# First layer of a four-layer graph network: units of one tile by two column blocks, degrees tile by tile, second layer's jobs in another order

## What was changed

A unit is now one tile by two column blocks: 128 rows of `adjT` by 1024 columns, in one contiguous piece, still 512 KB. Natural rows are asked for one tile ahead of the units that need them (before, one pair of tiles ahead), and the degree, its power, the scaled features and the bias are made for one tile at a time. The last two tiles come with blocks 0 and 1 first, then 2 and 3; all four `rows` follow the last product. The list of jobs is reordered, with eight early jobs in place of six.

```diff
+        adjT_rows = T["adjT"].rearrange("(t p) n -> t p n", p=P)
...
-        NP = NT // 2
-        pairs0 = [(m, c) for m in range(NP - 2) for c in range(NC)]
-        pairs0 += [(NP - 2, 0), (NP - 2, 1), (NP - 1, 0), (NP - 1, 1)]
-        pairs0 += [(m, c) for c in range(2, NC) for m in (NP - 2, NP - 1)]
-        last_pair = {c: max(n for n, p in enumerate(pairs0) if p[1] == c) for c in range(NC)}
+        NQ = NC // 2
+        pairs0 = [(t, q) for t in range(NT - 2) for q in range(NQ)]
+        pairs0 += [(t, q) for q in range(NQ) for t in (NT - 2, NT - 1)]
+        last_pair = {c: max(n for n, p in enumerate(pairs0) if p[1] == c // 2) for c in range(NC)}
...
-                sp.dma_start(A[:, n % SLOTS0, :, :], adj_halves[m, :, :, c * CW:c * CW + CW])\
-                    .then_inc(pair_loaded[n % SLOTS0], 16)
+                sp.dma_start(A[:, n % SLOTS0, :, :].rearrange("p a w -> p (a w)"),
+                             adjT_rows[t, :, 2 * q * CW:2 * q * CW + 2 * CW]).then_inc(pair_loaded[n % SLOTS0], 16)
...
             load_natural(0)
-            load_natural(1)
             load_x(0)
             load_pair(0)
...
             load_pair(1)
+            load_natural(1)
             load_pair(2)
+            load_pair(3)
             load_natural(2)
-            load_pair(3)
             load_natural(3)
             load_x(1)
...
+            for t in range(3, NT - 2):
+                load_natural(t + 1)
+                if t % 2:
+                    load_x((t + 1) // 2)
+                load_pair(2 * t)
+                load_pair(2 * t + 1)
+            n = 2 * NT - 4
+            load_natural(NT - 1)
+            load_pair(n)
+            load_pair(n + 1)
+            sp.dma_start(W0T, weight("W0T")).then_inc(w0_loaded, 16)
+            load_pair(n + 2)
...
+            load_pair(n + 3)
...
-            def inverse_degrees(m):
-                t = slice(2 * m, 2 * m + 2)
-                pool.wait_ge(deg_read, m + 1)
-                pool.tensor_tensor(dis[:, t], dis[:, t], mhalf[:, 0:2], ALU.pow).then_inc(dis_ready, 1)
+            def inverse_degree(t):
+                pool.wait_ge(deg_read, t + 1)
+                pool.tensor_tensor(dis[:, t:t + 1], dis[:, t:t + 1], mhalf[:, 0:1], ALU.pow).then_inc(dis_ready, 1)
...
# ACT, the end of the first layer
-            high(n + 5)
-            copy_sums(0)
-            high(n + 6)
-            copy_sums(1)
-            high(n + 7)
-            copy_sums(2)
+            high(n + 3)
+            for c in range(NC):
+                copy_sums(c)
             normalise_rows(0)
-            normalise_rows(1)
-            copy_sums(3)
             job_high(act, 0)
             job_high(act, 1)
+            normalise_rows(1)
+            job_high(act, 2)
+            job_high(act, 3)
             normalise_rows(2)
-            for n in range(2, N_EARLY):
+            for n in range(4, N_EARLY):
                 job_high(act, n)
             normalise_rows(3)
...
# PE
             product(0)
             attention_vectors()
-            product(1)
-            product(2)
             pe.wait_ge(gw_made, 1)
-            for n in range(3, last_pair[1] + 2):
+            for n in range(1, len(pairs0)):
                 product(n)
             pe.wait_ge(w0_split, 1)
-            rows(0)
-            product(last_pair[2])
-            rows(1)
-            product(last_pair[3] - 1)
-            product(last_pair[3])
-            rows(2)
+            for c in range(NC):
+                rows(c)
             prepare_job(pe, 0)
             prepare_job(pe, 1)
-            rows(3)
+            pe.wait_ge(rows_read0, 2 * TC)
             prepare_job(pe, 2)
             prepare_job(pe, 3)
             pe.wait_ge(rows_read0, 3 * TC)
-            prepare_job(pe, 4)
-            prepare_job(pe, 5)
+            for n in range(4, N_EARLY):
+                prepare_job(pe, n)
...
# DVE, middle and end
+            for t in range(3, NT - 2):
+                split(t)
+                if t % 2 == 0:
+                    sum_natural(t + 1)
+                low(2 * t)
+                offset_degree(t + 1)
+                low(2 * t + 1)
...
-            job_low(v, 0)
-            job_low(v, 1)
+            job_low(v, 2)
+            job_low(v, 3)
             take_rows(3)
             row_variances(3)
-            for n in range(2, N_EARLY):
+            for n in range(4, N_EARLY):
                 job_low(v, n)
...
-        for kind, some in (("turn", (0, 1)), ("edge", (0,)), ("turn", (2,)), ("edge", (1,)), ("turn", (3,)),
-                           ("edge", (2,)), ("support", (0, 1, 2)), ("edge", (3,)), ("support", (3,))):
+        for kind, some in (("turn", (0,)), ("edge", (0,)), ("support", (0,)), ("turn", (1,)), ("edge", (1,)),
+                           ("support", (1,)), ("turn", (2, 3)), ("edge", (2,)), ("support", (2,)),
+                           ("edge", (3,)), ("support", (3,))):
...
-        N_EARLY = 3 * DK
+        N_EARLY = 4 * DK
```

More of the change, by code:

```diff
@@ L231, in graph_kernel @@
         avec = GW[:, 2:4, :].rearrange("p a d -> p (a d)")
-        NP = NT // 2
-        pairs0 = [(m, c) for m in range(NP - 2) for c in range(NC)]
-        pairs0 += [(NP - 2, 0), (NP - 2, 1), (NP - 1, 0), (NP - 1, 1)]
-        pairs0 += [(m, c) for c in range(2, NC) for m in (NP - 2, NP - 1)]
-        last_pair = {c: max(n for n, p in enumerate(pairs0) if p[1] == c) for c in range(NC)}
-        x_loaded = [sem(f"x_loaded{m}") for m in range(NP)]
+        NQ = NC // 2
+        pairs0 = [(t, q) for t in range(NT - 2) for q in range(NQ)]
+        pairs0 += [(t, q) for q in range(NQ) for t in (NT - 2, NT - 1)]
+        last_pair = {c: max(n for n, p in enumerate(pairs0) if p[1] == c // 2) for c in range(NC)}
+        x_loaded = [sem(f"x_loaded{m}") for m in range(NT // 2)]
         pair_loaded = [sem(f"pair_loaded{i}") for i in range(SLOTS0)]
@@ L265, in load_pair @@
             def load_pair(n):
-                m, c = pairs0[n]
+                t, q = pairs0[n]
                 if n >= SLOTS0:
                     sp.wait_ge(done0, n - SLOTS0 + 1)
-                sp.dma_start(A[:, n % SLOTS0, :, :], adj_halves[m, :, :, c * CW:c * CW + CW])\
-                    .then_inc(pair_loaded[n % SLOTS0], 16)
+                sp.dma_start(A[:, n % SLOTS0, :, :].rearrange("p a w -> p (a w)"),
+                             adjT_rows[t, :, 2 * q * CW:2 * q * CW + 2 * CW]).then_inc(pair_loaded[n % SLOTS0], 16)
             def load_natural(t):
@@ L285, in _ @@
             load_pair(1)
+            load_natural(1)
             load_pair(2)
+            load_pair(3)
             load_natural(2)
-            load_pair(3)
             load_natural(3)
             load_x(1)
[L291 to L301, removed]
+            load_pair(4)
+            load_pair(5)
+            sp.dma_start(bias0[:, :], T["b0"].partition_broadcast(P)).then_inc(b0_loaded, 16)
+            for t in range(3, NT - 2):
[6 more added lines that the diff above has]
+            load_natural(NT - 1)
             load_pair(n)
             load_pair(n + 1)
-            load_natural(NT - 4)
+            sp.dma_start(W0T, weight("W0T")).then_inc(w0_loaded, 16)
             load_pair(n + 2)
[L306 to L316, removed]
             load_all(sp, [(Wedge_raw, weight("edge_w")), (Wsup_raw, weight("weight")),
@@ L319, in _ @@
                           (bias1[:, :], T["b1"].partition_broadcast(P))], w1_loaded)
-            for n in range(n + 8, len(pairs0)):
-                load_pair(n)
+            load_pair(n + 3)
             sp.wait_ge(wlr_out, 1)
@@ L334, in _, with add_bias @@
             pool.wait_ge(made, 4)
-            def inverse_degrees(m):
-                t = slice(2 * m, 2 * m + 2)
-                pool.wait_ge(deg_read, m + 1)
-                pool.tensor_tensor(dis[:, t], dis[:, t], mhalf[:, 0:2], ALU.pow).then_inc(dis_ready, 1)
-            def add_bias(m):
-                pool.wait_ge(b0_loaded, 16)
[L344 to L353, removed]
+            def inverse_degree(t):
+                pool.wait_ge(deg_read, t + 1)
+                pool.tensor_tensor(dis[:, t:t + 1], dis[:, t:t + 1], mhalf[:, 0:1], ALU.pow).then_inc(dis_ready, 1)
+            def add_bias(t):
+                pool.wait_ge(b0_loaded, 16)
+                pool.wait_ge(features0, t + 1)
+                pool.tensor_tensor(X[:, t, :], X[:, t, :], bias0[:, :], ALU.add).then_inc(bias_added0, 1)
+            for t in range(4):
+                inverse_degree(t)
+            for t in range(NT):
+                if t + 4 < NT:
+                    inverse_degree(t + 4)
+                add_bias(t)
             for c in range(NC):
@@ L369, in high, with scale @@
                 act.activation(MH[:, n % PAIRS0, :, :], A[:, i, :, :], ACT.Copy).then_inc(high0, 1)
[L371 to L376, removed]
+            def scale(t):
+                act.wait_ge(x_loaded[t // 2], 16)
+                act.wait_ge(dis_ready, t + 1)
```

(84 more changed lines are left out.)

## The program it belongs to

```python
# x: (2048, 256) float32; adj: (2048, 2048) float32, mostly zeros, not symmetric in its values
def L0(x, adj, W, b):
    deg = adj.sum(axis=1)
    dis = (deg + 1e-8) ** (-0.5)
    a_norm = dis[:, None] * adj * dis[None, :]
    return (a_norm @ x) @ W.T + b

def L1(x, adj, weight, bias, node_w, edge_w):
    node_att = softmax(x @ node_w, axis=0)
    h = x @ edge_w
    e = where(adj > 0, h @ h.T, -9e15)
    support = x @ weight
    return adj * (node_att * softmax(e, axis=1)) @ support + bias

x = layernorm(x + L0(x, adj, ...))     # the change acts here
x = layernorm(x + L1(x, adj, ...))     # and on the preparation of this one
x = layernorm(x + L2(x, adj, adj, ...))
x = layernorm(x + L3(x, adj, ...))
```

## Baseline

| what | before |
|---|---|
| time, median of 3 runs | 662.31 us (661.3 to 663.1) |
| the profiled execution | 662.76 us, span 661.0 us |
| PE, DVE, ACT, POOL busy over the span | 95%, 85%, 59%, 18% |
| a product matmul of the first layer (L163), from start to the next's start | 0.23 us (0.43 us in the first 5 us) |
| MH on ACT (L369), ML on DVE (L528) | 1.06 us, 1.22 us |
| PE idle in 80 to 100 us, in 100 to 120 us, in 120 to 140 us | 6.07, 0.00, 2.03 us |
| DMA rate from 20 to 100 us | 383 to 402 GB/s |
| last block of four tiles on DVE: X taken (L549), stats (L558), mv (L561) | 1.65, 1.40, 0.38 us |
| its roots and shifts on POOL (L357, L359) | 1.02, 0.21 us |
| a turned job read by ACT and by DVE (L742, L747) | 0.49, 0.69 us |

### Profiler output for the unedited kernel

How to read it: one execution, slowest core, us unless ns; L and a number is a source line. 1 busy time by engine, 2 the same in 40 slices (tenths; PEclk the granted TensorE clock), 3 DMA queues, 4 the chain that set the end, 5 groups by cost and what they waited for, 6 DMA issues and landing times.

```text
span 661.0 us, 9864 instructions
## 1 busy us (share of the span) xinstructions
PE 628.1 (95%) x3648; PEld 546.3 (83%) x3648; DVE 560.1 (85%) x1015; ACT 391.9 (59%) x612; POOL 116.4 (18%) x135
## 2 busy tenths in 40 slices
PE   1999969999999999999999999999999999999996
PEld 1887748888899999999997778888888878888896
DVE  4677679788889899999999999889989987867666
ACT  4565464554555565666689889688689426434320
POOL 0031241154033334344310000000000110100001
PEclk9999999999999999999999999999999999999998
DMA  8999991000312213132342333223311263273501
GB/s 331 399 402 399 403 377 81 1 2 1 128 64 82 111 63 130 65 128 82 111 134 72 122 97 97 95 65 95 97 63 64 70 216 122 98 284 132 188 1 63
DMA packets 39118, 91.46 MB, mean 138 GB/s; under 512 B 3616, under 2 KB 10400, under 8 KB 34976
## 3 DMA queue, kind: packets, MB, share of 16 engines
q1 hardware_dynamic: 39072, 90.85, 38.6%
HBM read 88.74 MB, written 2.10 MB: 137 GB/s over the span
## 4 chain that ended last, share of the span: by engine, by line
PE 62%; DVE 20%; issue 11%; POOL 3%; ACT 2%; DMA 1%; SPq 0%; POOLq 0%; DVEq 0%; ACTq 0%
PE PS L163 21%; PE PS L1589 9%; PE PS L813 9%; PE PS L177 7%; PE PS L782 7%; PE PS L1603 3%; PE PS L800 3%; DVE WL L1008 2%; DVE ring L1017 2%; POOL X L346 2%; DVE ring L997 1%; DVE ML L1266 1%; DVE Zacc L1757 1%; DMA A<-adjT 1%; PE PS L786 1%
## 5 line engine op out<-in xcount | busy, mean ns | idle before, releaser
L163 PE MATMUL PS<-MH,UH 128*128 128x512 f32 x256 | 103.6, 405 | 21.4 <-DVE UL L521 13.3
L163 PE MATMUL PS<-MH,UL 128*128 128x512 f32 x256 | 101.5, 396 | 0.0
L163 PE MATMUL PS<-ML,UH 128*128 128x512 f32 x256 | 101.3, 396 | 0.0
L163 PEld LDWEIGHTS PS<-MH,UH 128*128 128x128 f32 x256 | 48.6, 190 | 36.0 <-issue 14.1
L899 ACT ACTIVATE WH<-PS 128x512 fp32r<-128x512 f32 x64 | 37.7, 594 | 64.5 <-PE PS L800 64.4
L204 POOL TENSOR_TENSOR rstd<-rstd,mhalf 128x4 f32<-128x4 f32 (+1 forms) x9 | 11.5, 1273 | 300.7 <-DVE rstd L199 300.7
L1355 ACT ACTIVATE MH<-ring 128x1024 fp32r<-128x1024 f32 x32 | 33.8, 1060 | 50.7 <-PE PS L1589 34.3
L163 PEld LDWEIGHTS PS<-MH,UL 128*128 128x128 f32 x256 | 48.7, 190 | 11.5
L163 PEld LDWEIGHTS PS<-ML,UH 128*128 128x128 f32 x256 | 48.7, 190 | 10.3
L813 PE MATMUL PS<-UH,WH 128*128 128x256 f32 x192 | 56.1, 292 | 0.3 <-DVE WL L1008 0.3
L813 PE MATMUL PS<-UH,WL 128*128 128x256 f32 x192 | 54.4, 283 | 0.0
(11 more groups left out here) (210 smaller groups left out, 1839.6 us busy)
## 6 DMA issues: line engine op xcount, KB each, us to landing
natural<-adj SPq DMA_DIRECT2D x16, 1024.0 KB, 14.4
A<-adjT SPq DMA_DIRECT2D x32, 512.0 KB, 13.4
ring<-adj SPq DMA_DIRECT2D x16, 1024.0 KB, 4.8
ring<-adjT SPq DMA_DIRECT2D x32, 512.0 KB, 3.7
ring<-adjT SPq DMA_DIRECT2D x16, 1024.0 KB, 5.2
X<-x SPq DMA_DIRECT2D x8, 256.0 KB, 14.4
out<-X SPq DMA_DIRECT2D x3, 512.0 KB, 3.6
out<-X SPq DMA_DIRECT2D x2, 256.0 KB, 2.1
```

The lines of the kernel that those rows point to most:

```text
L163: last = pe.matmul(PS[:, bank + k, :], u[:, jt, fc], m, start=(jt == 0 and n == 0), stop=(jt == NT - 1 and n == 2))
```

## Measured

Slower: a run takes 0.65% more time than it did.

The changed kernel takes 666.88 us (666.52 to 667.04) against 662.65 us for the kernel before (661.3 to 663.1), a ratio of 1.0065 with an interval of 1.005 to 1.008: it is slower by about 4.2 us. Its profiled execution took 667.04 us, span 665.3 us.

A forecast was written before the change was run, and what follows sets the result against it. Transfers were taken to set the pace for the first 100 us, with PE keeping up and nearly full afterwards until the scores. 662.3 - 6.7 (earlier last product) + 2.3 (net idle behind it) = 657.9, say 658 us; range 653.5 to 662.5.

The forecast's parts named there:

- scores start at 150.5 us: Behind the first layer's products: scores were forecast to start near 150.5 us, against 154.92 us before.
- PE keeps up, the last product ends near 102.5 us: First layer: last unit lands near 97 us; its split (1.06 and 1.22) and one product (2.75) end near 102.5 us.
- strongest way to fail: First layer: late degrees cost 0.4 us in each of 16 tiles, and job waits come to 7 us; then 664.5 us.
- a sum that doesn't come out: First layer on PE: from 11.2 us, 32 products of 2.75 us, slow first ones and attention vectors last to about 101.5.
- The products of the kernel before ended at 109.2 us without rows: First layer's end before the change: products ended at 112.02 us with 2.87 us of rows between, so 109.2 without.
- forecast gain of 6.7 us: First layer: products ending near 102.5 us in place of 109.2 us, 6.7 us gained.
- the earlier start: Start of the first layer: first unit lands some 2.6 us sooner, PE starts near 11.2 us in place of 13.27.
- 2.3 us more idle time behind the products: Between last product and scores: 4.3 us more idle than the 2.03 us before, less about 2 us, 2.3 net.
- the 2 us taken off because support jobs fill time: Behind the products: support jobs now fill time between turns, taking about 2 us off the added idle time.
- Nothing later changes: From the start of the scores on: nothing changes, so no further gain or loss.

## Looking back

### Why the prediction was wrong

The prediction was 658.0 us, with a range up to 662.5; the kernel took 666.88.

The main cause of the measured outcome is the second half of the change, the four rows behind the last product together with the new order of jobs. Put alone into the kernel before, it made 671.69 us, against 662.14 us for the kernel before beside it: 9.5 us more. The first half (units, loads and degrees of the first layer), the difference between that kernel and the changed one, gives back only 4.8 us (671.69 to 666.88). Of the loss, 4.6 us come from moving the rows alone (666.71 us), 5.0 from the new jobs on top; undoing the jobs in the changed kernel gave 3.7 (663.16 us).

The mechanism is cover. Each block of four tiles must be taken from PSUM, get its statistics on DVE, its roots on POOL and its normalisation on ACT before it can be transposed, and after that it is copied and split before the next product can use it. In the kernel before, three units of the first layer (2.75 us each) stood between or behind the rows of blocks 0 and 1, while this chain ran. In the changed kernel PE finds nothing to do: it is idle 1.67, 4.24 and 1.79 us, and the half clock (0.50 granted) behind the longest idle time costs 2.2 us more.

That is why the kernel is slower than before. Why it is slower than the forecast is another matter: the forecast had the scores start at 150.5 us, they start at 159.05, and the whole of this is already there at the end of the last product, 111.0 us in place of 102.5.

Point by point:

- "PE keeps up, the last product ends near 102.5 us": this step failed, and it is the one that turned the sign. It ended at 111.0 us. The prediction counted bytes and matmuls in a tile and set them against each other, but the pace was set by neither. The last unit landed near 96.3 us, about when it was forecast (97), and then waited. The degree of the next tile stood behind the first low half of this tile on DVE, so scale, sum, halves, offset and power made a loop of 6.2 us in a tile where PE needs 5.46. With the offset moved ahead of the low half, one line, the last product ended at 103.7 us and the kernel took 660.14 us, faster than the kernel before even with the new ending in it. The prediction had named this loop as its strongest way to fail, at 0.4 us in each of 16 tiles, 6.4 us; it costs about 0.7 in each tile that it paces and 7.3 us in all. The other 1.2 us are a sum that doesn't come out: 32 products of 2.75 us from 11.2 us on, with the first one slow (5.46 us) and the attention vectors (2.05 us), end at 104.0 us and not at 101.5.
- "The products of the kernel before ended at 109.2 us without rows": a misreading. The chain had left PE at 114.91 us, and two products ran behind that, unseen; the right figure is 114.5. The forecast gain of 6.7 us was thus the difference of two wrong ends. The measured gain is 3.5, of which 2.15 is the earlier start (11.12 in place of 13.27 us), which came as said (11.2). With the end read rightly and the rest as it was, the sum would have given 652.6 us, further off still: the misreading helped by luck.
- "2.3 us more idle time behind the products": mis-sized, it is 7.8 us. The two waits that it named were right (the edge product of block 0 was to wait 2 us, measured 1.67; that of block 1 4 to 5, measured 4.24). A third, of 1.79 us, wasn't named, so there are 5.7 us of idle time more than the 2.03 us of before, where 4.3 were forecast. The half clock (2.2 us) was not in the sum. And the 2 us taken off because support jobs fill time didn't show: 5.7 and 2.2 already make up the 7.8. That the stretch from the last product to the scores was forecast as 48.0 us and measured 48.1 is luck: the misread end made the same stretch of the kernel before look like 45.7 us instead of 40.3, which cancelled the 5.5 us missing here.
- "Nothing later changes": right, the 4.29 us at the start of the scores is the whole difference.

The right sum would have been -3.5 + 7.8 = +4.3 us, where 4.2 were measured.

### What to carry to other kernels

Before counting bytes and matmuls for a software pipeline, close the loop: follow one tile through the in-order queues back to the same instruction of the next tile, and compare that length with the busiest engine's time. Here one small instruction placed behind a large one cost 6.7 us (666.88 to 660.14). And work that waits for nothing is worth most where a long serial chain starts; taking it away to finish a stage in one piece lengthened the next stage (7.8 us) by more than the best order of jobs tried here gave back (3.7 us). When an end is read from a chain of waits, check on the engine's own timeline that it does no more of that work after the chain has left it.

### What the runs showed of the hardware

- PE's granted clock fell from 1.00 to 0.50 (1.2 in place of 2.4 GHz) within a single idle time of 4.24 us, and the first ten matmuls behind it then started 0.43 us apart in place of 0.23. In all runs slow matmuls followed the waits of 3.10, 3.11, 3.89, 4.23, 4.24 and 4.62 us behind the first layer; behind waits of 1.66 to 1.83 us PE went on at 1.00. The single wait doesn't tell the whole of it: behind 3.10 and 3.11 us eight transposes still ran at 1.00, and the clock fell about when a second wait, of 0.74 us, began; and it fell just before the 3.89 us, behind waits of 1.70 and 0.32 us. The Trainium skill, TensorE: Matmul & The Clock Gate, section "What's actually happening", says that the clock is set to one of two levels by how busy the array has been; the trace agrees, with 0.50 and 1.00.
- The power of one column on POOL took 0.55 us when DVE was idle and 1.46 us when DVE had just begun a subtraction of two tiles in SBUF (1.22 us): with the offset moved ahead of the low half it alternates between the two from tile to tile, and in the changed kernel it is 1.46 in every tile from 37 us on. The Trainium skill, SBUF — State Buffer, section "SBUF: two separate sides", says that a DVE instruction with two inputs in SBUF and a GpSimd instruction that reads SBUF exclude each other at a shared pair of ports for the whole instruction. The trace agrees: at 80.80 us DVE began a low half, at 80.96 POOL the power, which ended 0.4 us behind the low half. So 0.9 us of the loop is this wait, in both tiles of a pair. Without it the loop would be 5.3 us, an estimate from 6.2 and 0.9, just under PE's 5.46; whether it would then still hold PE back was not tried.
